# A recurrent recommender on one core: the product of r*h as three rounded passes, placed behind the turn of x

## The diff under test

`W_AHH` gets a rounded part and a remainder like the other weight blocks, made by VectorE in the opening. In each steady step ScalarE makes `rh_hi` behind `au` and ahead of `h_hi`, GpSimd makes `rh_lo` behind the gathers of the step, and TensorE makes the product in three passes, now behind the input half of the next z gate and the turn of x. The closing steps are unchanged.

```diff
-        w_hi = sb("w_hi", [P, SPLIT, P], fp32r)
-        w_lo = sb("w_lo", [P, SPLIT, P], fp32r)
+        w_hi = sb("w_hi", [P, SPLIT + 1, P], fp32r)
+        w_lo = sb("w_lo", [P, SPLIT + 1, P], fp32r)
...
+        rh_hi = sb("rh_hi", [P, B], fp32r)
+        rh_lo = sb("rh_lo", [P, B], fp32r)
...
# GpSimd, step
                     gather(i, k + AHEAD)
+                if exists(i, k) and not opening(i, k):
+                    pool.wait_ge(rh_hi_ready, t - LAG + 1)
+                    nc.gpsimd.tensor_tensor(rh_lo[:], rh[:], rh_hi[:].bitcast(fp32), ALU.subtract).then_inc(rh_lo_ready, 1)
...
# ScalarE, step
                     nc.scalar.activation(au[:], ps_au[:], ACT.Sigmoid, bias=col(AUG_U)).then_inc(au_ready, 1)
+                if gru and aug:
+                    act.wait_ge(rh_ready, s + 1)
+                    nc.scalar.activation(rh_hi[:], rh[:], ACT.Copy).then_inc(rh_hi_ready, 1)
...
# VectorE, step
+                if opening(i, k) and k == 0:
+                    dve.wait_ge(rest_w_loaded, 16)
+                    nc.vector.tensor_copy(w_hi[:, W_AHH, :], w[:, W_AHH, :]).then_inc(setup_step, 1)
+                    dve.wait_ge(setup_step, 3)
+                    nc.vector.tensor_tensor(w_lo[:, W_AHH, :], w[:, W_AHH, :], w_hi[:, W_AHH, :].bitcast(fp32),
+                                            ALU.subtract).then_inc(last_w_ready, 1)
...
# TensorE, opening_step
                 if k == LAG - 1:
+                    pe.wait_ge(last_w_ready, 1)
                     pe.wait_ge(x_lo_ready, k + 2)
...
# TensorE, steady_step
                 exact(ps_a, W_AHX, state_hi, state_lo, True, False)
-                pe.wait_ge(rh_ready, s + 1)
-                mm(ps_a[:], w[:, W_AHH, :], rh[:], start=False, stop=True).then_inc(ah_done, 1)
                 if exists(i, k + 1):
                     input_gate(i, k + 1, ps_z, W_IZ, z_ready, False)
                 if exists(i, k + 2):
                     pe.wait_ge(x_lo_ready, t + 2)
                     turn_x(i, k + 2)
+                pe.wait_ge(rh_hi_ready, s + 1)
+                mm(ps_a[:], w_hi[:, W_AHH, :], rh_hi[:], start=False, stop=False)
+                mm(ps_a[:], w_lo[:, W_AHH, :], rh_hi[:], start=False, stop=False)
+                pe.wait_ge(rh_lo_ready, s + 1)
+                mm(ps_a[:], w_hi[:, W_AHH, :], rh_lo[:], start=False, stop=True).then_inc(ah_done, 1)
```

More of the change, by code:

```diff
@@ L189, in recommender @@
         ah_hi_ready, ah_lo_ready = map(sem, ("ah_hi_ready", "ah_lo_ready"))
+        rh_hi_ready, rh_lo_ready, last_w_ready = map(sem, ("rh_hi_ready", "rh_lo_ready", "last_w_ready"))
         rh_ready, su_ready, keep_ready, take_ready, ah_ready, constants_set = map(
```

## The program it belongs to

```python
def gru_step(h, x):
    r = sigmoid(i_r + h_r); z = sigmoid(i_z + h_z)      # i = x @ W_ih.T + b, h_* = h @ W_hh.T + b
    n = tanh(i_n + r * h_n)
    return (1 - z) * n + z * h

unit = concatenate([hs, cand, hs - cand, hs * cand])
att = sigmoid(prelu(prelu(unit @ W1 + b1) @ W2 + b2) @ W3 + b3)

def aug_step(h, (x, s)):                                 # x: the GRU's state, s: its score
    r = sigmoid([x, h] @ aug_Wr + br); u = s * sigmoid([x, h] @ aug_Wu + bu)
    h_hat = tanh([r * h, x] @ aug_Wh + bh)
    return (1 - u) * h + u * h_hat
...
```

## Where the time went without the edit

| | |
|---|---|
| median of 3 runs | 552.78 us (552.77 to 553.98) |
| the profiled execution | 552.54 us, span 550.7 us |
| TensorE (PE) busy | 533.8 us, 97% |
| VectorE (DVE) busy | 493.8 us, 90% |
| ScalarE (ACT) busy | 318.2 us, 58% |
| GpSimd (POOL) busy | 251.6 us, 46% |
| granted TensorE clock | 1.0 throughout |
| the chain that ended last | PE 81%, DVE 11%, issue 3% |

### Profiler output for the unedited kernel

How to read it: one execution, slowest core, us unless ns; L and a number is a source line. 1 busy time by engine, 2 the same in 40 slices (tenths; PEclk the granted TensorE clock), 3 DMA queues, 4 the chain that set the end, 5 groups by cost and what they waited for, 6 DMA issues and landing times.

```text
span 550.7 us, 7427 instructions
## 1 busy us (share of the span) xinstructions
PE 533.8 (97%) x2319; PEld 372.0 (68%) x2319; DVE 493.8 (90%) x827; ACT 318.2 (58%) x504; POOL 251.6 (46%) x269
## 2 busy tenths in 40 slices
PE   5889999999999999999999999999999999999997
PEld 2455676776776776767767766767767767766684
DVE  6579799999999999999999999999999999999666
ACT  1354565665666665666656656656656656665443
POOL 6777855454364463553653644634535545000000
PEclk9999999999999999999999999999999999999999
DMA  5323411423521312322213224223204306002100
GB/s 117 50 51 51 124 24 30 105 23 31 101 26 32 95 29 44 80 33 62 60 35 79 43 31 85 41 27 96 35 22 99 35 19 115 1 0 79 39 1 0
DMA packets 15739, 28.26 MB, mean 51 GB/s; under 512 B 5302, under 2 KB 5687, under 8 KB 15724
## 3 DMA queue, kind: packets, MB, share of 16 engines
q0 software_dynamic: 6656, 13.64, 18.1%
q1 hardware_dynamic: 9068, 14.44, 8.1%
HBM read 27.96 MB, written 0.11 MB: 51 GB/s over the span
## 4 chain that ended last, share of the span: by engine, by line
PE 81%; DVE 11%; issue 3%; ACT 2%; DMA 2%; SPq 0%; DVEq 0%; ACTq 0%
PE ps_a L826 6%; PE ps_a L697 4%; PE ps_z L699 4%; PE ps_z L698 3%; PE ps_z L697 3%; PE ps_au L699 3%; PE ps_au L697 3%; PE ps_au L698 3%; PE ps_a L698 3%; PE ps_a L699 3%; PE ps_x L688 3%; PE ps_att L753 2%; PE ps_r L791 2%; PE ps_a L814 2%; PE ps_r L697 2%
## 5 line engine op out<-in xcount | busy, mean ns | idle before, releaser
L317 POOL DMA_INDIRECT rows<-recent_emb,idx_now x200 | 215.3, 1076 | 54.4 <-issue 47.9
L348 POOL TENSOR_TENSOR pace<-identity 128x1 f32<-128x1 f32 x41 | 23.9, 583 | 152.4 <-DVE h L603 152.4
L414 ACT ACTIVATE n<-n_pre,sm 128x512 f32<-128x512 f32 x50 | 36.2, 724 | 51.9 <-DVE n_pre L578 51.9
L432 ACT ACTIVATE h_hi<-h 128x512 fp32r<-128x512 f32 x50 | 31.6, 632 | 26.2 <-DVE h L603 25.0
L364 ACT ACTIVATE x_hi<-ps_x 128x512 fp32r<-128x512 f32 x50 | 29.6, 593 | 29.3 <-PE ps_x L688 29.3
L826 PE MATMUL ps_a<-rh,w 128*128 128x512 f32 x90 | 45.9, 591 | 0.0
L428 ACT ACTIVATE au<-ps_au,sm 128x512 f32<-128x512 f32 x50 | 34.4, 688 | 18.0 <-PE ps_au L699 17.3
L425 ACT ACTIVATE ar<-ps_a,sm 128x512 f32<-128x512 f32 (+1 forms) x50 | 32.7, 654 | 20.3 <-PE ps_a L814 10.4
L570 DVE SCALAR_TENSOR_TENSOR rhn<-ps_nh,sm,r 128x512 f32<-128x512 f32 x50 | 37.1, 743 | 7.0 <-PE ps_nh L762 4.9
L438 ACT ACTIVATE hhat<-ps_a,sm 128x512 f32<-128x512 f32 x45 | 31.0, 688 | 19.2 <-PE ps_a L826 17.8
L599 DVE TENSOR_TENSOR rh<-ar,ah 128x512 f32<-128x512 f32 (+1 forms) x55 | 35.0, 637 | 7.6 <-ACT ar L425 7.6
(11 more groups left out here) (222 smaller groups left out, 1409.6 us busy)
## 6 DMA issues: line engine op xcount, KB each, us to landing
score_all<-score_dram SPq DMA_DIRECT2D x50, 256.0 KB, 3.8
rows<-recent_emb,idx_now POOLq DMA_INDIRECT x200, 3.6
w<-weights SPq DMA_DIRECT2D x1, 512.0 KB, 3.7
w<-weights SPq DMA_DIRECT2D x1, 256.0 KB, 3.5
score_dram<-score SPq DMA_DIRECT2D x13, 8.0 KB
w<-weights SPq DMA_DIRECT2D x1, 192.0 KB, 2.7
idx_raw<-recent_idx SPq DMA_DIRECT2D x1, 100.0 KB, 2.0
w<-att_w SPq DMA_DIRECT2D x1, 64.0 KB, 3.3
```

The source lines that it names most:

```text
L317: nc.gpsimd.indirect_dma_start(rows[:, k % RING, c, :], None, recent_emb, bass.IndirectOffsetOnAxis(ap=idx_now[:, (k // AHEAD) % 2, k % AH ...
L414: nc.scalar.activation(n[:], n_pre[:], ACT.Tanh, bias=col(IH_N)).then_inc(n_ready, 1)
```

## Forecast, written ahead of the run

TensorE was taken to set the pace. Some 34 plain steps losing about 0.35 us net (+12) and some 11 scoring steps keeping the gain (-2) gave 563 us, range 547 to 578.

## Measured

New time over old: 1.067, so slower.

The kernel with the change takes 590.27 us (590.19 to 590.33) against 552.88 us before: a ratio of 1.067, 95% interval 1.065 to 1.069, 37.4 us or 0.83 us per steady step. It was forecast at 563 us with a range of 547 to 578, so the direction was right and the size too small by a factor of 3.7 (37.4 against 10.2).

What follows compares the result with a forecast made beforehand.

Steps and rivals of the forecast that it cites:

- the second cost: GpSimd's whole-tile subtraction and VectorE's two-operand instructions wait for each other, 0.3 to 1.0 us, in a VectorE 90% busy.
- the latency of the candidate: Candidate complete 0.96 us later, at 264.87 instead of 263.91, because its last pass must wait its turn behind other TensorE work.
- on the same loop: VectorE's mutual waiting with GpSimd was said to land on the candidate's loop; the sum gave it no separate term.
- the longer way: Path to the candidate through rounding, subtraction and three passes behind the turn of x; candidate forecast 0.96 us later.
- Scoring steps, with more slack, keep the gain: Some 11 steady steps that carry scoring were to keep TensorE's saving, -2 us in the sum.
- The latency term: Later candidate adds 0.2 to 0.6 us waiting ahead of ah_lo's pass; some 34 plain steps lose about 0.35 net, +12.
- the candidate's loop: From the candidate through hhat, take, ah, x_lo, rhn and ah_lo to its TensorE pass, with 0.32 us spare before the change.
- TensorE hardly waits: At the product's last pass: rh_lo takes 1.30 us, done at 264.37, 0.27 us before the pass wants it.
- The gain of 0.17 us per step on TensorE: Three passes take 0.69 us against 0.86 for the fp32 product; over 45 steps at best 7.5 us off.
- The 545.5 us: Strongest opposite case: latency hides in VectorE's slack, no contention, every step 0.17 us shorter; faster overall given 0.26.

## Review

### Why the prediction was right in direction and wrong in size

**The main cause.** GpSimd's new subtraction `rh_lo` reads two tiles from SBUF while VectorE makes `hc` (state times candidate item) and `h_lo` (the state's remainder), which read two tiles each as well, and the two engines take turns. The subtraction waits out `hc` and then holds `h_lo` up: in the step looked at it ended 1.15 us after `hc`, and `h_lo` 0.54 us after it. `h_lo` went from 0.69 to 1.64 us in the steady part, a hole of 0.93 us per step in an engine that was busy 95% of the time there. The subtraction kept (with its rounding on ScalarE), its result unused and the product put back as one fp32 matmul, the kernel took 589.6 us, nearly all of the loss. With GpSimd filling the remainder's tile with zeros instead of reading tiles, at about the same delay, `h_lo` was back at 0.69 us and the time at 564.9. With a subtraction of a constant tile added to the kernel before, and no rounding or passes, the time was 578.7 when it ran beside `hc` and `h_lo` and 554.2 when it ran beside `x_lo` (the input's remainder) and `rhn` (the reset gate times a product of the state), which read one operand from PSUM. The Trainium skill, "SBUF — State Buffer", section "Who interferes with whom", says that a VectorE instruction with two SBUF inputs contends with a GpSimd instruction that reads SBUF and not with one that only writes it, and that one with at most one SBUF input does not, outside the modes that use both ports. All three agree with the runs: `h_lo` took 1.64 us beside the subtraction and 0.69 beside the fills, and `x_lo` and `rhn` kept their 0.68 and 0.74 beside the added subtraction.

**The step that failed: the second cost was seen and left out of the sum.** The prediction read from the one-element pace instruction, which ended 0.06 us after a VectorE instruction, that the two engines wait for each other, and gave the hole 0.3 to 1.0 us. That was right: 0.93. But its sum took 0.35 net per plain step for the latency of the candidate alone and let the hole fall together with it "on the same loop", at no cost of its own. Two things were wrong in that. The hole needs no loop, since VectorE itself was nearly as full as TensorE: the prediction took its 90% from the whole launch, while in the steady part VectorE had 1.97 us idle in the 40.17 of four steps and in the end gave up 0.39 of them. From one `hc` to the next a plain step already took VectorE 9.33 us, and three steps of four grew by 0.96, the whole hole. And the two costs fell together at the larger of them, not at the smaller: the hole alone cost 37.0 us, the longer way alone 12.3, both together 37.4. The account closes with the hole as a term: 45 x 0.93 less 45/4 x 0.39 is 37.5 us. Both figures are measured on the kernel after, so this is bookkeeping and no forecast.

**"Scoring steps, with more slack, keep the gain": failed, through the hole.** The two steps of four that carry scoring went from 11.89 to 12.04 and from 10.13 to 10.86. Where nothing held `h_lo` up they kept a gain: 11.72 and 10.08 with GpSimd filling the tile, 11.75 and 10.06 when the third pass read the rounded part again and nothing was subtracted.

**The latency term: right in mechanism, its size in part by luck.** The prediction had the candidate's loop lose about 0.35 net per plain step, three steps of four, and put the time at 563. With the hole gone and GpSimd's delay kept, the time was 564.9. But the loss then sat in two steps of four, at 0.68 and 0.50 us, and not in three at 0.35: too many steps and too little for each came out even. With no subtraction at all the time was 555.9, still 3 us above before though TensorE's product is shorter. There TensorE waited for `ah_lo`, as the prediction had said; whether the rounding or the later place of the product makes these 3 us stays open.

**"TensorE hardly waits" for the remainder: missed by a little.** The subtraction was put at 1.30 us and took 1.68 on average, so the forecast spare 0.27 us was not there: in the step shown the remainder ends at 280.45 and the pass that reads it starts at 280.50. From 100 to 500 us TensorE stood idle 4.5 us for it. The 1.30 was built from a fixed part of 0.62, the time of the one-element instruction, that was itself mostly a wait for VectorE. The Trainium skill, "GPSIMD Engine Reference", section 3.1, gives GpSimd 1.96 times VectorE's time for an fp32 tensor_tensor over 2048 elements. The added subtraction of a constant tile, beside `x_lo` and `rhn`, took 1.04 us at 512 elements, which is 1.5 times VectorE's 0.68, so for this size the measured number decides.

**The gain of 0.17 us per step on TensorE** shows in a scoring step with the hole away (11.72 against 11.89) and never reached the end: TensorE was idle 14.5 us of 300 in the steady part after, where it had none before. The 545.5 us that the prediction gave for the gain alone is a little high, as 45 x 0.17 off 552.78 would be 545.1; nothing hangs on it.

### What to carry to other kernels

Before giving elementwise work to an idle GpSimd, look at what VectorE does at that moment: here the work cost VectorE 0.74 to 0.93 us per step beside instructions with two SBUF operands, and beside instructions with a PSUM operand it cost the launch 1.4 us instead of 25.9. Take an engine's slack from the stretch where the change acts and not from the launch's average, and when two engines are both near full there, treat both as the bound. A cost that was noticed in a row belongs in the sum as a term of its own; here the larger of it and its neighbour set the time.

### What the runs showed of the hardware

Of GpSimd's subtraction and a VectorE instruction with two SBUF operands the one that started first ran through, and the other's recorded time held the wait. A GpSimd instruction that had been waiting went ahead of VectorE's next one: in the plain steps shown, the subtraction came between `hc` and `h_lo`, though VectorE's gap there is 0.13 us or less. Where the added subtraction of a constant tile started 0.02 us ahead of `hc`, it took 1.04 us and `hc` 1.57.

The one-element pace instruction lasts 0.62 us at the median in the kernel before, where it mostly meets `hc`, and 0.195 where it came behind the added subtraction beside `x_lo` and `rhn`: most of a short GpSimd instruction's recorded time can be a wait. The remainder's subtraction took 1.27 us even at its shortest and that of the constant tile 1.04; they differ in the output's type and in reading two tiles or one twice, and no run here tells which of these makes the difference.
